# Layer two's first six evictions in front of VectorE's wait for the looked-up entries, and the edge-table products later on TensorE

**Profile.** One profiled execution on the slowest core, in us unless ns is written; L12 is line 12 of the kernel. 1 busy time (PEld: TensorE's weight loads), 2 busy tenths in 40 slices (PEclk: granted clock), 3 DMA queues, 4 the chain that ended last, 5 costly groups with the idle time before them and its releaser, 6 DMA issues.

```text
span 201.7 us, 2682 instructions
## 1 busy us (share of the span) xinstructions
PE 173.3 (86%) x913; PEld 86.0 (43%) x913; DVE 133.6 (66%) x342; ACT 96.1 (48%) x156; POOL 74.1 (37%) x78
## 2 busy tenths in 40 slices
PE   7559999999999946999996058989999999999970
PEld 2224434345445412338653013469445543444460
DVE  2479999959999936893470028823577917589872
ACT  5679999545774489980005001020146114449732
POOL 5999999402454440000067600510000004545700
PEclk9979999999999996999699559999999999999998
DMA  5999998893331269173001100260000000022414
GB/s 176 295 414 370 358 334 214 351 389 73 127 136 53 105 185 367 39 281 138 3 0 1 1 0 0 89 206 2 0 0 5 0 0 0 0 107 104 159 68 126
DMA packets 11740, 26.62 MB, mean 132 GB/s; under 512 B 2706, under 2 KB 3167, under 8 KB 11723
## 3 DMA queue, kind: packets, MB, share of 16 engines
q1 hardware_dynamic: 11082, 24.91, 34.9%
q0 software_dynamic: 640, 1.50, 3.3%
HBM read 20.79 MB, written 5.61 MB: 131 GB/s over the span
## 4 chain that ended last, share of the span: by engine, by line
PE 41%; DVE 30%; DMA 9%; issue 9%; POOL 5%; SPq 2%; ACT 1%; DVEq 0%; POOLq 0%; ACTq 0%
PE f_psum L1553 13%; PE f_psum L1680 12%; POOL f_looked L939 5%; DVE f_st L1252 4%; DVE f_a L1187 4%; DVE f_z L1279 4%; PE f_psum L1648 4%; DMA f_stage<-in_adjT 3%; DVE f_tx L1174 3%; PE f_psum L1497 3%; DMA f_x_agg<-low_bits 2%; PE f_psum L1579 2%; PE f_psum L1586 2%; DVE f_scratch L1212 2%; DVE f_x_agg L1156 2%
## 5 line engine op out<-in xcount | busy, mean ns | idle before, releaser
L1553 PE MATMUL f_psum<-f_a,f_x 128*128 128x512 f16 (+3 forms) x264 | 59.5, 371 | 9.0 <-DVE f_x_agg L1303 9.0
L1497 PE MATMUL f_psum<-f_x_agg,f_a 128*128 128x512 f16 (+3 forms) x242 | 55.3, 387 | 4.8 <-DVE f_a L1187 4.6
L1553 PEld LDWEIGHTS f_psum<-f_a,f_x 128*128 128x128 f16 (+1 forms) x264 | 26.0, 101 | 35.5 <-DVE f_x_agg L1303 9.3
L1497 PEld LDWEIGHTS f_psum<-f_x_agg,f_a 128*128 128x128 f16 (+3 forms) x242 | 23.8, 101 | 35.8 <-DVE f_a L1187 7.6
L960 POOL TENSOR_TENSOR f_x<-f_x,f_scratch 128x512 f32<-128x512 f32 (+1 forms) x11 | 14.0, 1279 | 45.8 <-ACT f_scratch L1097 45.8
L1680 PE MATMUL f_psum<-f_w,f_x_agg 128*128 128x512 f16 x120 | 27.5, 379 | 0.0
L1049 ACT ACTIVATE f_x_agg<-f_psum 128x512 f16<-128x512 f32 (+1 forms) x12 | 6.0, 553 | 41.9 <-PE f_psum L1553 41.9
L935 POOL TENSOR_TENSOR f_x<-f_x 128x512 f16<-128x512 f32 (+1 forms) x11 | 12.7, 1159 | 24.4 <-ACT f_x L1018 24.4
L939 POOL DMA_INDIRECT f_looked<-in_adj,f_look_i x8 | 10.4, 1298 | 29.7 <-DVE f_look_i L1233 27.6
L1212 DVE SCALAR_TENSOR_TENSOR f_scratch<-f_x_agg,f_c,f_psum 128x500 f16<-128x500 f16 x20 | 13.9, 732 | 6.0 <-DMA f_x_agg<-low_bits 3.9
L1680 PEld LDWEIGHTS f_psum<-f_w,f_x_agg 128*128 128x128 f16 x120 | 11.8, 98 | 13.8
(11 more groups left out here) (246 smaller groups left out, 223.0 us busy)
## 6 DMA issues: line engine op xcount, KB each, us to landing
f_stage<-in_adjT SPq DMA_DIRECT2D x9, 677.0 KB, 6.4
zrows<-f_z SPq DMA_DIRECT2D x10, 258.0 KB, 2.4
f_x<-in_x SPq DMA_DIRECT2D x10, 256.0 KB, 6.5
out<-f_stage SPq DMA_DIRECT2D x10, 256.0 KB, 2.0
f_scratch<-low_bits SPq DMA_DIRECT2D x4, 625.0 KB, 8.3
f_x_agg<-low_bits SPq DMA_DIRECT2D x4, 625.0 KB, 6.9
f_shared<-in_wT SPq DMA_DIRECT2D x1, 1024.0 KB, 12.5
f_stage<-in_wqT SPq DMA_DIRECT2D x1, 1024.0 KB, 5.3
```

The costliest lines, as they stand in the source:

```text
L1497: last = mm(psum[0:m, L0_BANK[i], :], a16[0:r, k, i * P:i * P + m], x16[0:r, h, k, :], start=(k == 0 and h == 0), stop=(k == KT - 1 and h ...
L1553: last = mm(psum[:, A_BANK[n % 6], 0:w], x216[0:r, h, k, t * P:(t + 1) * P], a16[0:r, k, c0:c0 + w], start=(k == 0 and h == 0), stop=(k == ...
```

**Starting point.**

| | us |
|---|---|
| median of 3 runs | 203.9 (203.6 to 203.95) |
| the profiled execution's own time | 203.54 |
| its span | 201.7 |
| PE busy | 173.3 (86%) |
| DVE busy | 133.6 (66%) |
| ScalarE (ACT) busy | 96.1 (48%) |
| POOL busy | 74.1 (37%) |

**Reference program.**

```python
q = (x[sub] @ Wq.T + bq).reshape(-1, 8, 64)
k = (x[obj] @ Wk.T + bk).reshape(-1, 8, 64)
att = ((q * k).sum(-1) / np.sqrt(64)).T
scores = jnp.zeros((8, n, n)).at[:, sub, obj].set(att)
scores = jnp.where((1 - adj).astype(bool)[None], -jnp.inf, scores)
scores = scores.at[:, di, di].set(1e-07)
x = _layernorm(x + (jax.nn.softmax(scores, axis=2).sum(axis=0) / 8) @ x)
x = _layernorm(x + jax.nn.relu(jnp.einsum('nd,od->no', adj @ x, W) + b))
```

**Modification.** Three things are edited. On DVE the six evictions `agg_low(0)` to `agg_low(5)` stand ahead of `count()` and its wait for the looked-up entries; before, all six stood behind that wait. On PE the 20 products `hit` begin at step 24 of the first half where they began at step 13 (the last at 46, before 35), the 80 sums stand in one piece after step 48, before in two pieces after steps 38 and 40. Each of the eight later insertion points in the second half moves eight steps on, so that `prefix` follows step 12 where it followed step 4, and 10 steps follow the last insertion where 18 did.

```diff
-FILTER_AT = [13 + (6 * j) // 5 for j in range(UN)]
-SUMS_AT = (38, 40)
-AT = [4, 8, 11, 22, 24, 28, 40, 48]
+FILTER_AT = [24 + (6 * j) // 5 for j in range(UN)]
+SUMS_AT = 48
+AT = [12, 16, 19, 30, 32, 36, 48, 56]
...
+            for n in range(6):
+                agg_low(n)
             count()
-            agg_low(0)
             number()
-            for n in range(1, 6):
-                agg_low(n)
...
-                        if step == SUMS_AT[0]:
+                        if step == SUMS_AT:
                             union(0, EC - UC // EP)
-                        if step == SUMS_AT[1]:
                             union(EC - UC // EP, EC).then_inc(union_ps, 1)
```

**Estimate beforehand.** Around two PE waits (4.5 and 9.0 us) runs a chain from table evictions to correction that PE's bulk work cannot shorten. Terms 2.8 + 3.3 + 2.3 + 0.3 - 0.5 = 8.2 us: 203.9 to 195.7 us, range 193.6 to 198.8.

**Effect.** Change in run time: -4.3%.

The ratio to the time before is 0.957, with a 95% interval of 0.951 to 0.964. On the 203.9 us that stand above, that is 195.2 us; the forecast was 195.7, with a range of 193.6 to 198.8. The executions of the changed kernel lie between 194.23 and 204.84 us, median 199.66. Some of them, the profiled one of 203.91 us among them, are some 9 us longer; in the profiled one the 64 products of the queries and keys ran at low clock, and the kernel before has longer executions too (up to 207.3 us beside 202.9 us on one chip), so the comparisons leave such executions out. What follows reads the changed kernel from a second profile of the same program, of 194.30 us with a span of 192.4 us.

The account below looks back on a forecast made before the run.

Parts of the forecast that it names:

- first wait: PE's 4.5 us wait for the first table eviction goes; without the clock drop the chain gains about 1.7 us.
- the steps between the two parts of the sums: Sums in one piece drop 1.1 us of layer two between their parts; `count` ends some 2.8 us earlier in all.
- From `count` to the across product: With evictions ahead of `count`, `prefix` follows it at once; net gain 3.3 us.
- three terms: Behind `count`: eviction 0.7 and four steps 3.35 us gone; steps behind `prefix` 3.4 from 1.9; slot wait 0.8 less.
- The wait at `prefix`: The 9.0 us at agg_low(0) become work; PE waits some 6 to 7 us at `prefix` instead.
- Behind the last insertion: In layer two's second half 10 steps of 0.29 us remain of 18: 2.3 us gained.
- the narrower blocks between the insertions: Narrower blocks between the second half's insertion points give perhaps 0.3 us.
- The evictions beside POOL's reads: DVE's evictions running beside POOL's reads may cost 0.5 us.
- The way to slower: Reads slowed by evictions lose 3 us; clock low through some 20 steps after `prefix`, about 8 us: 206 us; slower 0.03.

Follow-up runs that it names:

- a variant in which the wait was only 2.4 us: Kernel before with the six evictions ahead of `count` and the eight insertion points eight steps later, products and sums as before; ratio 0.987, profiled execution 199.54 us.

**Why the prediction was right in the time, and where its steps missed.**

The main cause: one chain sets the end, namely table evictions, sums, candidates, POOL's reads, `count`, and then the small products, reads and DVE steps of the correction. The change takes other work and slow clock out of that chain, and layer-two work from behind it. The span went from 201.7 to 192.4 us. The evictions moved ahead of the wait for the reads gave 2.9 us when made alone; the later table products and sums gave 3.0 us alone, 2.8 of them where they act, from the first table eviction to the first read; both together gave 6.2 us. The later insertion points (where PE issues the correction's products in layer two's second half) gave the last 3.1 us of the span on top of these, 2.9 of them in the two stretches that they act on. Made alone, seven steps later instead of eight, they lengthened the span by about 2 us.

- **The length of the first wait is not the gain; the table evictions gain from the clock.** The prediction held that PE's 4.5 us wait goes, that DVE's first table eviction comes no earlier, and that the gain is 1.7 us at the evictions and 1.1 us from the steps between the two parts of the sums. With the products and sums alone moved, the wait fell to 0.2 us and the kernel gained 3.0 us of span, with PE's later wait grown from 9.0 to 10.6 us. Before, the clock stood at 0.50 from 77.0 to 80.4 us; in the changed kernel it stays at 1.00 there, and the 20 evictions take 14.15 us from first to last in place of 15.91, 1.76 less, about as forecast. From the last of them to the first read it takes 8.58 us in place of 10.08: 1.5 us, 0.4 more than the 1.1 forecast. What was left out there is that the sums also begin sooner after the evictions: 0.2 us after the next to last, before 0.8. The products and the sums were always moved together, so this split comes from the timelines and not from a run of its own.
- **The clock within the sums was not priced.** The prediction took the sums for equally fast in either place. In a first profile of the changed kernel the 80 sums took 6.81 us, in a second one 5.04; the clock of the same microsecond stood at 0.50 in the first and at 1.00 in the second, the lower and the higher of its two levels (1.2 and 2.4 GHz). First the one, then the other, from 92 to 93 us (behind the window PE's busy share and the matmuls that touch it; the clock is the third number from the end):

```profile
92.00:93.00 1.00, 1.00 (x11) 1.00 (x12) 0.00 (x0) 0.00 (x0) 0.00 (x0) 0.50 0.00 0
```

```profile
92.00:93.00 1.00, 1.00 (x21) 1.00 (x19) 0.00 (x0) 0.00 (x0) 0.00 (x0) 1.00 0.07 25
```

  PE is busy all the time in both. The clock fell in the second too, but at 94.0 us, with less than 1 us of the sums left, where in the first it fell at 91.5 us. The kernel before is no exception: there it fell at 97.5 us, just behind the first 76 sums. In all eight profiles, of this change and of parts of it, it fell 2.2 to 5.5 us after the first sum, and how many of the sums were left then sets the price; that little was left in the second profile was not forecast. The one piece is not needed for it: with evictions and insertions changed and the sums in their two old pieces, 76 of them took 6.32 us, with the evictions alone 4.51. The Trainium skill, "TensorE: Matmul & The Clock Gate", says under "What's actually happening" that the clock is set by how busy the array has been lately, and notes that the count of slow matmuls differs between runs of one kernel. The two levels and the difference between runs of one program agree with it here (6.81 and 5.04 us); a busy share of 1.00 in the profile did not keep the clock up.
- **From `count` to the across product (which spreads the numbered slots), 3.3 us forecast, 3.13 measured (8.78 to 5.65 us).** With the evictions alone it was 3.38. The prediction's three terms hold. `prefix`, the first product that needs `count`, comes 0.2 us after it in place of 4.0 (3.8 us gained, about 4 forecast); the four steps behind it run at low clock (3.57 us for 8 matmuls, forecast 3.4; 1.8 us lost to the slots, 1.5 forecast); and no evictions stand ahead of the slots (1.1 us gained, 0.8 forecast). That the clock falls because of PE's wait agrees with a variant in which the wait was only 2.4 us: there the clock stayed at 1.00, the 8 matmuls took 1.89 us and the stretch 3.88 us.
- **The wait at `prefix`, 6 to 7 us forecast, was 5.9 us**, and it costs only those four slow steps: with the old insertion points it was 7.9 us and the stretch behind it no longer.
- **Behind the last insertion, 2.3 us forecast, 2.24 measured; the narrower blocks between the insertions gave 0.62, not 0.3.** In the change without the insertion points both were as before (20.20 and 6.11 us). The prediction priced the insertions as a gain of their own. The run with them alone speaks against it: while the evictions stand behind `count`, `prefix` comes 7.5 us after `count` in place of 4.0, and PE then waits 1.9 us for the next block's eviction, together more than they give.
- **The evictions beside POOL's reads cost nothing; 0.5 us was forecast.** From the first read to `count` it takes 15.19 us before and 15.15 after. This term was wrong.
- **Given back at the end, 0.23 us**, which the prediction did not have: from `out_tile(0)` to the end it takes 43.34 us in place of 43.11. It goes with the insertion points: the three kernels that have them late take 43.34 to 43.42 us there, the four others 43.08 to 43.11.

The sum came out too small: 8.2 us forecast, 8.7 by the ratio, 9.3 by the two spans. By the stretches it lacked 0.5 us at the table products and sums, 0.5 at the reads and 0.3 at the narrower blocks, and had 0.2 too much from `count` to the across product and 0.2 at the end; another 0.3 lies ahead of the first table eviction, where it was there before the first moved product (DVE's last layer-norm statistics start at 70.48 us in place of 71.00) and so is not the change's. That the misses partly cancel is luck. The way to slower, the clock low for some 20 steps behind `prefix`, did not come: it was back up after the four steps, before the slots. A fall elsewhere was not forecast: in the first profile of the changed kernel, of 203.91 us, the 64 products of queries and keys ran at 0.50 of the clock and took 13.75 us, in the second 7.25:

```profile
129.07 13.75 PE L1646 MATMUL f_psum<-f_scratch,f_stage 128*128 128x64 f32 x64
```

```profile
127.12 7.25 PE L1646 MATMUL f_psum<-f_scratch,f_stage 128*128 128x64 f32 x64
```

PE had waited 1.6 us for the gather shortly before in the first, 0.8 us in the second. Whether that difference decides it was not tried, so the cause stays open; with the evictions alone PE waited 1.3 us there and the products took 7.25 us.

**What to carry to other kernels.**

In an engine that works in order, look for work that is ready but stands behind a long wait, and move it ahead: the gain is the work that no longer follows the wait, even if the other engine stands still as long as before (2.9 us here from moving the evictions alone, with 6.8 us of PE's idle time left). A removed wait is worth what the chain that sets the end gains, not its length. Moving filler work in front of a wait pays only if it can run there: here later insertion points lengthened the span by about 2 us while the evictions they needed stood behind that wait (seven steps later), and shortened it by about 3 us once they did not (eight steps later).

**What the runs showed of the hardware that was not expected.**

The granted clock fell to 0.50 while PE was busy without a break. At the 80 one-column sums or just behind the bulk of them it did so in all eight profiles, the kernel before among them, 2.2 to 5.5 us after the first sum; in two executions of one program they took 6.81 us where it fell early and 5.04 where it fell late. With 64-column products in f32 it did so in one profile of the eight (64 in 13.75 us in place of 7.25). POOL's eight indirect reads took the same time with and without six DVE evictions beside them (15.15 and 15.19 us to `count`). A wait of PE of 4.5 us or more at `prefix` or at the block ahead of it was followed by low clock: eight matmuls in 3.35 to 3.59 us in six profiles, after 10.6 us of waiting most of the next eight too (2.89 us). One wait of 2.4 us was followed by eight in 1.89.
